# Two PSUM banks each for the linear half and the second product from the first expert tile on

### What does this kernel compute?

```python
h = take(W.T, x) + b + positions                 # 8 x 256 tokens, width 128
h = h + gelu(ssm(layernorm(h)))                  # diagonal linear recurrence, scanned along each row
z = layernorm(h)
logits = z @ router_w.T + router_b               # 8 experts
val, idx = top_k(logits, 2); weights = softmax(val)
for each of the two chosen experts e of a token:
    h1, h2 = split(z @ fc1_w[e].T + fc1_b[e])    # 256 and 256
    y_e = (silu(h1) * h2) @ fc2_w[e].T + fc2_b[e]
out = h + sum of weights * y_e
```

### Which lines change?

From tile 0 on, the linear half and the second product alternate between two banks. The last group's transposes move to the bank of the tile transposes (`ps_t`), its logits and positions to free columns of bank 0, which the tile tables use. Tiles 0 and 1 are written out ahead of the loop, and the last group's norm copies, transposes and logits come behind tile 1's gate on ScalarE and behind tile 0's second product on TensorE. Its choice, slots, counts and table come one tile later on VectorE than before (the choice at tile 2 in place of 1, the slots at 3 in place of 2, the late table at 5 in place of 4). Two idle products between tiles 0 and 1 are gone, and three waits are added: tile 3's transpose waits for the last group's copy, its logits wait for the second tile table, and the late count waits for its slots. The reading of the logits and positions by group is cut from the diff.

```diff
-def sides(i):
-    return i % 2 if i >= MIXED else 0
-
-
-def bank_user(i):
-    earlier = [t for t in range(i) if sides(t) == sides(i)]
-    return earlier[-1] if earlier else None
...
-        ps_lg = banks[7][:, 0:GT * NE]
-        ps_pos = banks[7][:, GT * NE:2 * GT * NE]
-        ps_bT = banks[7][:, 2 * GT * NE:2 * GT * NE + 2 * P]
+        ps_lg = [banks[0 if g == NG - 1 else 7][:, 256:256 + GT * NE] for g in range(NG)]
+        ps_pos = [banks[0 if g == NG - 1 else 7][:, 384:384 + GT * NE] for g in range(NG)]
+        ps_bT = banks[7][:, 0:2 * P]
...
-            for i in range(NTILES):
+            gated(0)
+            weigh(0)
+            expert_weights(2)
+            gated(1)
+            early_owners(1)
+            expert_weights(3)
+            early_table(1)
+            for i in range(2, NTILES):
                 if i + 2 < NTILES:
                     if i + 2 == FULL[0]:
                         dve.wait_ge(s_table, 4)
@@ -796,17 +793,14 @@
                     expert_weights(i + 2)
                 gated(i)
                 weigh(i)
-                if i == 0:
-                    early_owners(1)
-                if i == 1:
-                    early_table(1)
+                if i == 2:
                     choose(3)
-                if i == 2:
+                if i == 3:
                     find_slots(3)
                     late_counts()
-                if i == 3:
+                if i == 4:
                     late_owners()
-                if i == 4:
+                if i == 5:
                     late_table()
...
                     act.wait_ge(s_lg, g)
-                    a.copy(xnT[:, :], ps_xT[0][:, :]).then_inc(s_xnT, 2)
+                    a.copy(xnT[:, :], ps_t[:, :]).then_inc(s_xnT, 2)
                     return
...
-                a.activation(ysb[i][:, :], ps_o[sides(i)][:, 0:D], ACT.Identity, scale=gate_w[:, i:i + 1]).then_inc(s_oe, 1)
+                a.activation(ysb[i][:, :], ps_o[i % 2][:, 0:D], ACT.Identity, scale=gate_w[:, i:i + 1]).then_inc(s_oe, 1)
...
-            for i in range(NTILES):
+            gate(0)
+            router_gates(0)
+            turn_copy(2)
+            gate(1)
+            normed_x(3)
+            copy_xnT(3)
+            keep(0)
+            for i in range(2, NTILES):
                 gate(i)
                 if i in CHUNKS:
                     router_gates(CHUNKS.index(i))
+                if i == 2:
+                    turn_copy(3)
                 if i + 2 < NTILES:
                     turn_copy(i + 2)
-                if i == 0:
-                    normed_x(3)
-                    copy_xnT(3)
-                if i >= 1:
-                    keep(i - 1)
-                if i == 1:
+                keep(i - 1)
+                if i == 2:
                     second_rows(3)
...
             def turn_last_x():
                 g = NG - 1
-                pe.wait_ge(s_xnT, 2 * g)
+                pe.wait_ge(s_te, 3)
                 for j in range(GT):
                     pe.wait_ge(s_xn, GT * g + j + 1)
-                    ins = te.transpose(ps_xT[0][:, j * P:(j + 1) * P], rows[:, 0, GT * g + j, 0:D], ident[:, :])
+                    ins = te.transpose(ps_t[:, j * P:(j + 1) * P], rows[:, 0, GT * g + j, 0:D], ident[:, :])
...
-                else:
+                elif g < NG - 1:
                     pe.wait_ge(s_slot, g)
                     pe.wait_ge(s_diff, 2 * g)
-                te.matmul(ps_lg, one_row[:, :], rb_row[:, None, :].to_broadcast([1, GT, NE]), start=True, stop=False)
+                else:
+                    pe.wait_ge(s_table, 4)
+                te.matmul(ps_lg[g], one_row[:, :], rb_row[:, None, :].to_broadcast([1, GT, NE]), start=True, stop=False)
...
+                if part == 2:
+                    pe.wait_ge(s_slot, NG)
                 pe.wait_ge(s_seen, part + 2)
...
                 else:
                     pe.wait_ge(s_te, i)
+                if i == 3:
+                    pe.wait_ge(s_xnT, 2 * NG)
                 te.transpose(ps_t[:, 0:P], xt[:, i, 0:D], ident[:, :]).then_inc(s_tp, 1)
...
                                     xT[i % 2][:, :], start=True, stop=True)
                 ins.then_inc(s_gate, 1)
-                if bank_user(i) is None:
+                if i == 0:
                     pe.wait_ge(s_gel, 2 * NG - 1)
-                    if i > 0:
-                        pe.wait_ge(s_xnT, 2 * NG)
+                elif i == 1:
+                    pe.wait_ge(s_xnT, 2 * NG - 2)
                 else:
-                    pe.wait_ge(s_a, 2 * bank_user(i) + 2)
+                    pe.wait_ge(s_a, 2 * i - 2)
                 for c in range(2):
...
             def second(i):
                 at = pe.value_load(tile_wi[0:1, i:i + 1], min_val=0, max_val=(NE - 1) * WE)
-                if bank_user(i) is None:
+                if i == 0:
                     pe.wait_ge(s_gel, 2 * NG)
-                    if i > 0:
-                        pe.wait_ge(s_slot, NG)
+                elif i == 1:
+                    pe.wait_ge(s_slot, NG - 1)
                 else:
-                    pe.wait_ge(s_oe, bank_user(i) + 1)
+                    pe.wait_ge(s_oe, i - 1)
                 for c in range(2):
                     pe.wait_ge(s_a, 2 * i + c + 1)
-                    ins = te.matmul(ps_o[sides(i)][:, 0:D], act_h[i % 2][:, c * P:(c + 1) * P],
+                    ins = te.matmul(ps_o[i % 2][:, 0:D], act_h[i % 2][:, c * P:(c + 1) * P],
                               w_sb[:, bass.ds(at + W1 + c * D, D)], start=(c == 0), stop=(c == 1))
...
             first(0)
-            for i in range(NTILES):
+            turn(2)
+            first(1)
+            second(0)
+            turn_last_x()
+            first(2)
+            second(1)
+            list_tiles(1)
+            turn(3)
+            logits(3)
+            for i in range(2, NTILES):
                 if i + 2 < NTILES:
                     turn(i + 2)
-                if i == 0:
-                    idle_products(2, ps_vs)
-                if i == 0:
-                    turn_last_x()
                 if i + 1 < NTILES:
                     first(i + 1)
-                if i == 0:
-                    list_tiles(1)
                 if i == FULL[0]:
                     pe.wait_ge(s_table, 4)
                 if i == FULL[1]:
                     pe.wait_ge(s_table, 6)
                 second(i)
-                if i == 0:
-                    logits(3)
-                if i == 1:
+                if i == 2:
                     positions(3)
+                if i == 3:
                     count_rows(2)
-                if i == 2:
+                if i == 4:
                     find_ends(2)
-                if i == 3:
+                if i == 5:
                     list_tiles(2)
```

More of the change, by code:

```diff
@@ L57 @@
 CHUNKS = [0, 2, 4, FULL[0], 13, EARLY, 21, 25, 29, 33, 36, NTILES]
-MIXED = 8
 MIX_AT = 9
@@ L603, in choose @@
                 dve.wait_ge(s_lg, g + 1)
-                logit = ps_lg.rearrange("p (j e) -> p j e", e=NE)
+                logit = ps_lg[g].rearrange("p (j e) -> p j e", e=NE)
                 for j in range(GT):
@@ L624, in find_slots @@
                 step(v.tensor_tensor(ptmp[:, :, :, :],
-                                     ps_pos[:, None, :].to_broadcast([P, K, GT * NE])
+                                     ps_pos[g][:, None, :].to_broadcast([P, K, GT * NE])
                                      .rearrange("p k (j e) -> p k j e", e=NE),
@@ L726, in gated @@
                     q = slice(c * P, (c + 1) * P)
-                    v.scalar_tensor_tensor(act_h[i % 2][:, q], ps_l[sides(i)][:, q],
+                    v.scalar_tensor_tensor(act_h[i % 2][:, q], ps_l[i % 2][:, q],
                                            w1b[i % 4][:, 2 * HID + 2 + c:2 * HID + 3 + c],
@@ L1044, in logits @@
                     pe.wait_ge(s_const, 1)
-                else:
+                elif g < NG - 1:
                     pe.wait_ge(s_slot, g)
                     pe.wait_ge(s_diff, 2 * g)
-                te.matmul(ps_lg, one_row[:, :], rb_row[:, None, :].to_broadcast([1, GT, NE]), start=True, stop=False)
+                else:
+                    pe.wait_ge(s_table, 4)
+                te.matmul(ps_lg[g], one_row[:, :], rb_row[:, None, :].to_broadcast([1, GT, NE]), start=True, stop=False)
                 for j in range(GT):
                     pe.wait_ge(s_xnT, 2 * g + j // 2 + 1)
-                    ins = te.matmul(ps_lg[:, j * NE:(j + 1) * NE], xnT[:, j * P:(j + 1) * P], rw_sb[:, :],
+                    ins = te.matmul(ps_lg[g][:, j * NE:(j + 1) * NE], xnT[:, j * P:(j + 1) * P], rw_sb[:, :],
                                     start=False, stop=(j == GT - 1))
@@ L1062, in positions @@
                     pe.wait_ge(s_const, 1)
-                te.matmul(ps_pos, ones_b[:, :],
+                te.matmul(ps_pos[g], ones_b[:, :],
                           seen[:, g:g + 1, :].to_broadcast([P, GT, NE]), start=True, stop=False)
@@ L1066, in positions @@
```

(14 more changed lines are left out.)

### What does the profiler show before the change?

The page is one execution under the profiler, slowest core; times in us unless marked ns, Lnnn a source line. Parts: engine busy times, 40 slices in busy tenths (PEclk is TensorE's granted clock), DMA queues, the critical chain, the costliest instruction groups (busy, mean ns, idle before and its releaser), DMA issues.

```text
span 185.1 us, 3532 instructions
## 1 busy us (share of the span) xinstructions
PE 131.6 (71%) x807; PEld 102.3 (55%) x807; DVE 116.1 (63%) x480; ACT 72.8 (39%) x236; POOL 93.3 (50%) x114
## 2 busy tenths in 40 slices
PE   0092969989696499674981199989969799967800
PEld 0030417648473277354951198988869788964200
DVE  1886569896994896852751148565647665652464
ACT  2031634183651231643320246656557555563000
POOL 5877790000684871683377336645546456446000
PEclk9999586996999956998597569999999999999555
DMA  4211239410432512331232133333300100010497
GB/s 132 78 44 43 57 111 203 115 60 0 117 130 57 202 47 58 88 86 43 63 101 69 46 86 88 100 92 85 76 20 23 37 32 28 30 43 13 128 313 239
DMA packets 15093, 15.65 MB, mean 85 GB/s; under 512 B 2995, under 2 KB 11701, under 8 KB 15074
## 3 DMA queue, kind: packets, MB, share of 16 engines
q1 hardware_dynamic: 11058, 9.43, 19.2%
q0 software_dynamic: 2784, 5.28, 9.0%
q10 hardware_dynamic: 1232, 0.72, 1.3%
HBM read 9.62 MB, written 6.27 MB: 86 GB/s over the span
## 4 chain that ended last, share of the span: by engine, by line
PE 38%; DVE 30%; issue 10%; another core or an unknown queue 7%; DMA 5%; ACT 4%; POOL 2%; DVEq 1%; SPq 1%; POOLq 0%; ACTq 0%
PE bank L1195 10%; PE bank L1171 8%; PE bank L1181 8%; PE bank L1013 5%; PE bank L1161 4%; DMA yres<-results 3%; DVE act_h L727 2%; DVE stats L599 2%; POOL results L367 2%; DVE mv L454 1%; DVE zst L586 1%; DVE res L597 1%; DMA prm<-prm_in 1%; DVE root_p L464 1%
## 5 line engine op out<-in xcount | busy, mean ns | idle before, releaser
L356 POOL DMA_INDIRECT sorted_rows<-rows,slot x32 | 32.8, 1026 | 34.1 <-DVE slot L629 25.3
L727 DVE SCALAR_TENSOR_TENSOR act_h<-bank,w1b,sil 128x128 f32<-128x128 f32 x78 | 23.6, 344 | 27.4 <-ACT sil L928 11.7
L1195 PE MATMUL bank<-w_sb,act_h 128*128 x156 | 27.9, 305 | 11.3 <-ACT ysb L948 8.4
L1181 PE MATMUL bank<-xT,w1b 128*128 128x128 f32 x156 | 26.1, 294 | 6.8 <-DVE act_h L727 6.3
L367 POOL DMA_INDIRECT results<-ysb,dest x22 | 21.6, 983 | 18.4 <-ACT ysb L948 9.4
L1195 PEld LDWEIGHTS bank<-w_sb,act_h 128*128 128x128 f32 x156 | 22.1, 204 | 14.2 <-issue 13.7
L928 ACT ACTIVATE sil<-bank,w1b 128x128 f32<-128x128 f32 x78 | 24.6, 373 | 10.5 <-PE bank L1171 9.1
L367 POOL DMA_INDIRECT results<-ysb,xt x17 | 17.4, 1022 | 19.2 <-ACT ysb L948 17.0
L1181 PEld LDWEIGHTS bank<-xT,w1b 128*128 128x128 f32 x156 | 22.2, 206 | 7.5 <-DVE act_h L727 6.7
L716 DVE COPY w1b<-w_sb 128x516 f32 x39 | 19.0, 488 | 10.8 <-issue 7.0
L1171 PE MATMUL bank<-xT,w1b 128*128 128x128 f32 x156 | 25.2, 285 | 0.0
(11 more groups left out here) (236 smaller groups left out, 189.3 us busy)
## 6 DMA issues: line engine op xcount, KB each, us to landing
w_sb<-w_all SPq DMA_DIRECT2D x8, 386.0 KB
xt<-sorted_rows SPq DMA_DIRECT2D x39, 65.0 KB, 1.8
yres<-results SPq DMA_DIRECT2D x8, 256.0 KB, 5.1
sorted_rows<-pad SPq DMA_DIRECT2D x1, 520.0 KB, 5.8
sorted_rows<-rows,slot POOLq DMA_INDIRECT x32
out<-res SPq DMA_DIRECT2D x2, 256.0 KB, 3.8
results<-ysb,dest POOLq DMA_INDIRECT x22
results<-ysb,xt POOLq DMA_INDIRECT x17
```

The lines of the kernel that those rows point to most:

```text
L356: gp.indirect_dma_start(sorted_rows[:, :], bass.IndirectOffsetOnAxis(ap=slot[:, k, t:t + 1], axis=0), rows[:, k, t, :], None).then_inc(s_s ...
L727: v.scalar_tensor_tensor(act_h[i % 2][:, q], ps_l[sides(i)][:, q], w1b[i % 4][:, 2 * HID + 2 + c:2 * HID + 3 + c], sil[i % 2][:, q], ALU.a ...
L1181: ins = te.matmul(ps_l[sides(i)][:, c * P:(c + 1) * P], w1b[i % 4][:, (2 + c) * P:(3 + c) * P], xT[i % 2][:, :], start=True, stop=True)
L1195: ins = te.matmul(ps_o[sides(i)][:, 0:D], act_h[i % 2][:, c * P:(c + 1) * P], w_sb[:, bass.ds(at + W1 + c * D, D)], start=(c == 0), stop=( ...
```

### How long did it take before?

| | before |
|---|---|
| median of 3 runs | 186.83 us (186.47 to 188.05) |
| the profiled execution's own time | 186.84 us |
| its span in the profile | 185.1 us |
| busy: PE, DVE, POOL, ACT | 71%, 63%, 50%, 39% |

### What did the forecast say?

With one bank each, TensorE, ScalarE and VectorE take turns at tiles 1 to 4, none full. Gains of 3.6 and 1.5 us less 0.5 us make some 4.6 us, weighed to about 4: 182.6 us, 8 in 10 between 178.5 and 187.3.

### What happened to the run time?

Slower: a run takes 1.2% more time than it did.

The changed kernel is slower by 1.2%: 190.66 us median of 26 runs (186.35 to 194.83) against 187.21 us (183.94 to 191.39) for the kernel before, a ratio of 1.0122 with a 95% interval of 1.0063 to 1.0182. The profiled execution took 189.99 us with a span of 188.3 us, against 186.84 and 185.1 before, so the traces show 3.2 us of it. Ratios leave disturbed runs out, so they are not those of the two medians. The work is nearly the same (TensorE has 805 matmuls on one page and 807 on the other); the order differs.

What follows compares the result with a forecast made beforehand.

Steps and rivals of the forecast that it cites:

- the term for the last group's routing: Last group's norm, choice and slots come behind more work, and bank 0 couples them with the tables: about 0.5 us back.
- counted at 1.5 us: At tile 1, which no longer waits for the last group's copies: about 1.5 us more gained.
- two banks let tiles 1 to 4 overlap: Linear halves and second products of tiles 1 to 4 overlap: about 0.9 us for each of four tiles, 3.6 us.
- The 2.5 us a tile: Tiles 1 to 4 before the change: 52 matmuls in 10 us at 13 a tile, clock 0.66.
- The 1.6 us: Time per tile expected with two banks, from a later stretch with 83 matmuls in 10 us at clock 1.00.
- The gate product of 1.60 us: In the chain at tiles 1 to 4, followed by a linear half of 1.22 us and a second product of 0.90 us.
- the unnamed waits: Behind tile 4, two stretches of 4.26 and 5.05 us where the chain waits for a queue the profile does not name.
- That case: The two stretches behind tile 4 end at a fixed time or with the last group's scatters: part of the gain lost.
- its strongest way to the other side: Unnamed waits grow, or another falls on a busier place: two more of 1.9 us each give 187.5 us.
- The other case: The two stretches behind tile 4 belong to a place in the instruction streams, start and end earlier, and the gain is kept.
- 4 us off 186.83 us: Whole kernel: some 4.6 us won up to tile 4, weighed down to about 4 us, predicted time 182.6 us.
- two waits of 1.9 us more: Waits that grow or fall on a busier place: two would use up the gain and give 187.5 us.

### Why was the prediction wrong?

The prediction was 182.6 us, between 178.5 and 187.3, with 0.12 for slower by over 1%; the kernel took 190.66 us, a ratio of 1.0122 to the kernel before.

- Main cause. Before the tiles reach their full pace, at about 116 us, GpSimd writes the last group's rows to the sorted list with eight scatters (indirect DMAs), 0.3 us apart, and the results that have queued up right behind them. In such a run much of what TensorE has done becomes known to the other engines microseconds late, and ScalarE goes on with the tiles about 2 us after the last of those DMAs. The change made the row scatters begin 2.5 us later (94.74 against 92.26 us) and, with two more results queued up behind them, the run end 5.1 us later (108.54 against 103.48 us). The tiles went on at 110.60 in place of 105.31 us, 5.29 us later. Two tiles more were done by then, worth 3.53 us (the kernel before takes that from tile 6 to 8), and the first three tiles behind the wait took 0.70 us longer: 5.29 - 3.53 + 0.70 is the 2.46 us that tile 8 is behind. Moving the eight row scatters on GpSimd, and nothing else, moved the waits with them: none was left at 98 to 114 us, and one of 5.16 us ended 2.1 us behind the run's new end at 131.74 us.
- The step that failed is the term for the last group's routing, which was to come later at a price of about 0.5 us. Its slots came 2.8 us later (93.70 against 90.92 us), and with them the run. Its transposes, put behind tile 1's gate, were held to the end of the third group's scatters and copied at 86.18 in place of 80.72 us, so its logits came behind tile 1's second product. On TensorE that alone used up what the tiles had won: tile 1's second product began 3.01 us earlier than before (85.26 against 88.27 us), since its gate on ScalarE now stands ahead of the last group's copies, which had been counted at 1.5 us; tile 2's began 0.13 us later (91.89 against 91.76 us).
- The logits also wait for the second tile table, with which they now share bank 0. In the changed kernel this wait was 0.29 us ahead of them. With the last group's work back at its old places and the sharing kept it was 3.72 us, the slots were still 2.0 us later than before, and the ratio was 1.0223 (1.0167 to 1.0279). With the old places, the logits in their old bank and one bank for the second product up to tile 2, the slots were as early as before and the ratio was 1.0004 (0.9868 to 1.0139).
- The Trainium skill ("PSUM — Partial Sum Buffer", PSUM bank collisions raise a hardware error) says that two engines must not use the same partitions of a bank at the same time even at different columns, which is why free columns of a bank in use bring waits with them. No run here shows a collision.
- That two banks let tiles 1 to 4 overlap, worth 0.9 us a tile and 3.6 us in all, is not seen in the pace of the tiles. The 2.5 us a tile were counted from 52 matmuls in 10 us, but 18 of these are the last group's and the tables'. The scaled copies of tiles 0, 1 and 2 came 3.57 and 3.11 us apart before and 3.93 and 3.09 us after the change. The 1.6 us were read from a stretch at a granted clock of 1.00; in 86 to 96 us the changed kernel had 0.54 and TensorE was busy for 9.46 of 10 us, so there it was full. Tiles 3 and 4 came 9.19 and 5.54 us earlier because they got through ahead of a wait, and the end of that wait does not depend on them.
- The gate product of 1.60 us that the prediction read in the chain was itself such a wait. What ScalarE needed to go on at 86.09 us was tile 1's gate half, and that is on record at 80.47 us with 0.67 us; it was held to 1.4 us behind the third group's scatters.
- Of the unnamed waits the prediction said that the gain is partly lost if they end with the last group's scatters. That case held, and I weighed it too low; I also took it that the scatters would not start later. The waits did not grow, as its strongest way to the other side had it (9.31 us in the chain before, 8.80 us after the change); their end moved. The other case, a place in the instruction streams, is not borne out: the same instructions ran without these waits once GpSimd's run was elsewhere, and no packet of an instruction queue is on record between 94 and 108 us of the kernel before.
- Its sums do not quite come out: 4 us off 186.83 us is 182.8, and two waits of 1.9 us more are 186.6 and not 187.5 us.
- The restart is slow in both kernels. Behind the wait the first three scaled copies took 6.43 us before (105.47 to 111.90) and 7.13 us after the change (110.76 to 117.89). In 106 to 116 us TensorE was granted 0.51 of its clock in the changed kernel, that is nearly all of the stretch at the lower of its two levels, against 0.80 before; it had no matmul on record from 108.57 to 112.42 us. The Trainium skill ("TensorE: Matmul & The Clock Gate", Part 1: The HAM clock gate) says that the clock follows recent use; the rows agree.
- With the row scatters of the kernel before put one result later, and no other edit, the ratio was 1.0103 (0.9999 to 1.0208). That fits a later run costing about as much as the change, but its interval ends at no change.

Not settled: whether the issue on GpSimd or the packets of its DMAs hold TensorE back, whether it is TensorE's writes or only its signals that are late, and why some of them pass at once inside such a run (the last group's transposes in the kernel before, 80.64 to 80.72 us). The recorded ends of TensorE are modelled and can't tell. That the run sets when the waits end is shown by moving it; how much of the 1.2% it makes up is read from one trace of each kernel, and the timed runs with the scatters elsewhere are too few to settle it.

### What carries over to other kernels?

Ask of every wait that the profile puts down to nothing what another engine was doing all through it; here GpSimd's timeline held the answer, 0.3 us from DMA to DMA. Before adding overlap ahead of such a wait, find what sets its end, and keep the inputs of that work early; two tiles more in front of it did not pay for an end that came 5.29 us later. Count a tile's time from the start of one tile to the next, and not from all the matmuls in a stretch. When something is moved to free columns of a bank in use, count the waits that the sharing adds, and whose work they wait for.

### What did the runs show of the hardware that was not expected?

In six kernels, ScalarE's first held work came 1.8 to 2.2 us behind the end of GpSimd's last back-to-back indirect DMA, whether that run had 9, 10, 11 or 12 DMAs (about 1.28 us each from start to start) and wherever it stood. Up to 11.01 us of idle time stood ahead of that work, while TensorE's own records go on for part of it. Other waits of several microseconds ended inside such runs. Dealing the same DMAs out broke the long wait up into ones of at most 2.6 us at 92 to 115 us, with others of up to 4.66 us behind, but did not save time (ratios 1.0257 and 1.0064). No run here had fewer of these DMAs, so whether that would save it is not shown.
